# Turning the tiles of an expert loop two ahead of their up products, with three turned tiles kept

## The chip, the cores and the metric

The kernel runs on one core of a Trainium2 chip. The metric is the device time of one execution in microseconds (us). Engines are named as the profile names them: PE is the matrix engine (PEld its weight loads), DVE the vector engine, ACT the scalar engine, POOL the gpsimd engine, SP the sync engine, which here only issues DMA transfers.

## The reference

The program runs two layers over 16 sequences of 128 tokens of 128 numbers. Each layer is a mixing step (attention in the first, weighted pooling in the second) and then a mixture of experts. The change lies in the experts of the second layer, which compute, cut to what matters:

```python
scores = softmax(x @ gate_w.T)                 # 2048 tokens, 8 experts
topk_w, topk_i = top_k(scores, 2)              # two experts for each token
topk_w = topk_w / (topk_w.sum(-1) + 1e-20) * 2.5
g = silu(x @ w_gate[e]) * (x @ w_up[e])        # 128 -> 176
expert_out = g @ w_down[e]                     # 176 -> 128
y = sum over the two experts of topk_w * expert_out
out = x_in + y + shared_swiglu(x)
```

The kernel doesn't compute all eight experts for all tokens. It sorts the 4096 pairs of token and expert into 40 tiles of 128 rows, each tile of one expert, and computes these.

## The kernel before, in words

Everything is float32. Every engine has its own list of instructions, written out by hand in the order in which it runs, and semaphores tie the lists together. The last phase of the program is a loop over the 40 tiles (`TILES1`), fully unrolled on every engine. A tile j passes through these steps:

1. **Load**, SP, line 576. The 128 rows of the tile come from device memory into slot j % 8 of a ring of eight (`xt1`, `RING1 = 8`). A row holds 128 numbers, the place where its result goes and its gate. From tile 8 on, SP first waits on `y1_sent` of the slot: the result of tile j - 8, which still uses the places in that slot, must have landed.
2. **Turn**, PE, line 1096 (`turn_tile1`). The tile is transposed into PSUM bank j % 2.
3. **Copy**, DVE, line 1901 (`turned1`). The turned tile is copied from that bank into an on-chip buffer, `xT1`; there are two of these.
4. **Up**, PE, line 1103 (`up1`). One product, in two passes, gives the gate half and the up half, 352 columns, of the tile's expert. It waits on `xT1_ready`, which the copy raises. The wait stands on a small register instruction (shown as ISA below) that works out which expert's weights to read.
5. **Silu**, ACT, line 1323, and **hidden**, DVE, line 1907 (`hidden1`): gate half through silu, times the up half.
6. **Turn of the hidden tile**, PE, line 1111 (`turn_hidden1`), and its copy, ACT, line 1328.
7. **Down**, PE, lines 1120 and 1121 (`down1`).
8. **Result**, DVE, line 1915 (`result1`): times the gate, into a ring of eight output buffers.
9. **Scatter**, POOL, line 744: an indirect DMA sends the 128 rows to their places in device memory. Its landing raises `y1_sent`.

In round j, PE runs up(j), turn(j+1), the hidden turn of j-1 and down(j-2), in this order; DVE runs copy(j+1), hidden(j) and result(j-2). A waiting instruction holds up all that stands behind it on its engine. After the loop SP reads the results back in four blocks (line 581), DVE adds each token's two results and the shared part (lines 1931 and 1933), and SP writes the output (line 594).

Of the kernel before, what the change touches and what calls it, by code (L numbers as in the profile page):

```python
# [13 lines left out]
P = 128  # L14
# [22 lines left out]
E1, F1 = 8, 176  # L37
# [5 lines left out]
TILES1 = B * P * 2 // P + E1  # L43
# [14 lines left out]
def attention_moe_kernel(nc, a, out, xs0_dram, ys_dram, xs1_dram, ys1_dram):  # L58
    ctx = ExitStack()
    with ctx:  # L60
        def sb(name, shape, dt=F32):
            return ctx.enter_context(nc.sbuf_tensor(name, shape, dt))

        def bank(name):
            return ctx.enter_context(nc.psum_tensor(name, [P, 512], F32))

        def sem(name):
            return ctx.enter_context(nc.semaphore(name))

        banks = [bank(f"bank{i}") for i in range(8)]  # L70
# [50 lines left out]
        wgu1 = sb("wgu1", [P, E1, 2 * F1])  # L121
# [97 lines left out]
        part = lambda n, m=1: late[:, W * n:W * (n + m)]  # L219
# [46 lines left out]
        hsh = [part(11 + c) for c in range(NS1)]  # L266
        xt1 = [late[:, 16 * W + RW * r:16 * W + RW * (r + 1)] for r in range(RING1)]
        yb1 = [late[:, 16 * W + RW * RING1 + P * r:16 * W + RW * RING1 + P * (r + 1)] for r in range(RING1)]
        xT1 = [part(22)[:, P * i:P * (i + 1)] for i in range(2)]
        ht1 = [spare[:, 1024 + 256 * i:1280 + 256 * i] for i in range(2)]  # L270
        hT1 = [spare[:, 1536 + 256 * i:1792 + 256 * i] for i in range(2)]
        sg1 = [spare[:, 2048 + 256 * i:2048 + 256 * i + F1] for i in range(2)]
# [113 lines left out]
        xT1_ready = sem("xT1_ready")  # L386
        gu1_in_ps = sem("gu1_in_ps")
# [360 lines left out]
        def _(pe):  # L748
# [197 lines left out]
            with pe.Fori(1, nr) as n:  # L946
                for r in ring:
                    j = RING * n + r
# [137 lines left out]
            def expert(j):  # L1086
                if words[j // 8] is None:
                    words[j // 8] = pe.value_load(words1[0:1, j // 8:j // 8 + 1], min_val=0, max_val=8 ** 8 - 1)
                return (words[j // 8] // 8 ** (j % 8)) % 8

            def turn_tile1(j):
                r = j % RING1
                pe.wait_ge(xt1_in[r], 16 * (j // RING1 + 1))
                if j >= 2:
                    pe.wait_ge(xT1_ready, j - 1)
                pe.transpose(banks[j % 2][:, 0:P], xt1[r][:, 0:P], ident[:, :]).then_inc(xT1_in_ps, 1)  # L1096

            def up1(j):
                e = expert(j)
                pe.wait_ge(xT1_ready, j + 1)  # L1100
                if j >= 2:
                    pe.wait_ge(ht1_ready, j - 1)
                pe.matmul(banks[2 + j % 2][:, 0:2 * F1], xT1[j % 2][:, :], wgu1[:, bass.ds(e, 1), :].rearrange("p o f -> p (o f)"),  # L1103
                          start=True, stop=True).then_inc(gu1_in_ps, 1)

            def turn_hidden1(j):
                pe.wait_ge(ht1_ready, j + 1)
                if j >= 2:
                    pe.wait_ge(hT1_ready, j - 1)
                for c in range(2):  # L1110
                    m = pe.transpose(banks[4 + j % 2][:, c * P:(c + 1) * P], ht1[j % 2][:, c * P:(c + 1) * P], ident[:, :])
                m.then_inc(hT1_in_ps, 1)

            def down1(j):
                e = expert(j)
                pe.wait_ge(hT1_ready, j + 1)
                if j >= 2:
                    pe.wait_ge(yb1_ready, j - 1)
                y = banks[6 + j % 2][:, 0:P]
                pe.matmul(y, hT1[j % 2][:, 0:P], wda1[:, bass.ds(e, 1), :].rearrange("p o d -> p (o d)"), start=True, stop=False)  # L1120
                pe.matmul(y, hT1[j % 2][:, P:2 * P], wdb1[:, bass.ds(e, 1), :].rearrange("p o d -> p (o d)"), start=False, stop=True).then_inc(y1_in_ps, 1)

            pe.wait_ge(plan1_ready, 1)
            pe.wait_ge(shared_in, NB)
            turn_tile1(0)
            for j in range(TILES1 + 2):
                if j < TILES1:
                    up1(j)
                if j + 1 < TILES1:
                    turn_tile1(j + 1)  # L1130
                if 0 <= j - 1 < TILES1:
                    turn_hidden1(j - 1)
                if j >= 2:
                    down1(j - 2)
# [196 lines left out]
        def _(dve):  # L1331
            v = nc.vector
# [509 lines left out]
            def bound_blocks():  # L1842
                cx.link(v.tensor_reduce(most1[:, :], ntf1[:, 0:NB - 1, :], AX_X, ALU.max))
                cx.link(v.tensor_tensor(upto1[:, :, :], ntf1[:, NB - 1, :].unsqueeze(1).broadcast_to([P, NB - 1, E1]),
                                        most1[:, :].unsqueeze(2).broadcast_to([P, NB - 1, E1]), ALU.min))
                cx.link(v.tensor_reduce(bound1[:, :], upto1[:, :, :], AX_X, ALU.add))
                v.tensor_copy(bounds1[:, :], bound1[:, :]).then_inc(bounds1_ready, 1)
# [48 lines left out]

            def turned1(j):
                dve.wait_ge(xT1_in_ps, j + 1)
                if j >= 2:
                    dve.wait_ge(gu1_in_ps, j - 1)  # L1900
                v.tensor_copy(xT1[j % 2][:, :], banks[j % 2][:, 0:P]).then_inc(xT1_ready, 1)  # L1901

            def hidden1(j):
                dve.wait_ge(silu1_done, j + 1)
                if j >= 2:
                    dve.wait_ge(hT1_in_ps, j - 1)
                v.tensor_tensor(ht1[j % 2][:, 0:F1], sg1[j % 2][:, :], banks[2 + j % 2][:, F1:2 * F1], ALU.mult).then_inc(ht1_ready, 1)

            def result1(j):
                r = j % RING1  # L1910
                dve.wait_ge(y1_in_ps, j + 1)
                if j >= RING1:
                    dve.wait_ge(y1_sent[r], 16 * (j // RING1))
                dve.wait_ge(xt1_in[r], 16 * (j // RING1 + 1))
                v.tensor_scalar(yb1[r][:, :], banks[6 + j % 2][:, 0:P], xt1[r][:, P + 1:P + 2], None, ALU.mult).then_inc(yb1_ready, 1)  # L1915

            turned1(0)
            for j in range(TILES1 + 2):
                if j + 1 < TILES1:
                    turned1(j + 1)  # L1920
                if j < TILES1:
                    hidden1(j)
                if j >= 2:
                    result1(j - 2)
                if j == RING1:
                    bound_blocks()
# [56 lines left out]
```

## Time and profile before

| What | Value |
|---|---|
| Time, median of 3 runs | 412.18 us (409.5 to 414.72) |
| Profiled execution, its own time | 411.84 us |
| Its span, first to last instruction | 410.1 us |
| PE busy | 353.7 us (86%) |
| DVE, ACT, POOL busy | 269.6, 243.9, 190.6 us |

The span and the busy times are of one profiled execution. The difference between its time and its span, 1.74 us, lies before the first and after the last instruction. The tile loop takes the last sixth of the span, from 329.8 to 396.7 us on PE and DVE.

### The profile page before, as it was taken

How to read it: one execution, taken by the hardware profiler on the slowest of the kernel's cores; microseconds unless marked ns; L12 is line 12 of the kernel's file. 1: busy time of each engine (PE TensorE's matmuls, PEld its weight loads, DVE VectorE, ACT ScalarE, POOL GpSimd, SP SyncE). 2: the span in 40 equal slices, each digit the busy share in tenths (PEclk: the TensorE clock that was granted, in tenths of full speed). 3: DMA queues.
4: the chain of work that ended last, by engine and by line, in shares of the span. 5: the costliest groups of instructions: out<-in, count | busy, mean ns of one | idle time of the engine just before them, and what ended most of it. 6: DMA issues, size and time to landing. Idle time of an engine off the chain costs nothing.

```text
span 410.1 us, 10395 instructions
## 1 busy us (share of the span) xinstructions
PE 353.7 (86%) x2765; PEld 270.0 (66%) x2765; DVE 269.6 (66%) x1133; ACT 243.9 (59%) x743; POOL 190.6 (46%) x273
## 2 busy tenths in 40 slices
PE   4999989899999955999999996399986879999950
PEld 4676766577777624889999995155573556777740
DVE  4576878788888884675665565668558345565552
ACT  2599979699999943555665552358765124444420
POOL 5422245244453346545545555116737416666650
PEclk9999999899999985999999999589999999999995
DMA  7505999689899025668757662421101122322255
GB/s 158 98 16 195 378 279 239 165 220 237 205 193 209 16 60 148 175 160 213 201 166 196 181 194 67 139 66 40 54 28 53 46 53 70 86 80 75 82 177 154
DMA packets 61073, 57.16 MB, mean 139 GB/s; under 512 B 6042, under 2 KB 49703, under 8 KB 60768
## 3 DMA queue, kind: packets, MB, share of 16 engines
q1 hardware_dynamic: 56288, 48.10, 45.5%
q0 software_dynamic: 4736, 8.47, 6.4%
q8 instruction: 22, 0.36, 0.4%
q14 instruction: 27, 0.22, 0.2%
HBM read 36.12 MB, written 21.73 MB: 141 GB/s over the span
## 4 chain that ended last, share of the span: by engine, by line
PE 51%; issue 13%; DVE 12%; DMA 12%; POOL 5%; ACT 5%; POOLq 1%; SPq 0%; DVEq 0%; ACTq 0%
PE bank L767 7%; PE bank L896 7%; PE bank L901 6%; PE bank L778 6%; DMA layer_outputs<-w_all 4%; PE bank L792 4%; POOL layer_outputs L744 3%; DMA xfT<-in_xfT_dram 3%; PE bank L1023 3%; DVE mx L1411 2%; DMA w_all<-layer_rows 2%; DMA qexp<-layer_outputs 2%; POOL layer_outputs L702 2%; PE bank L821 1%; PE bank L979 1%
## 5 line engine op out<-in xcount | busy, mean ns | idle before, releaser
L1215 ACT ACTIVATE hT<-bank,w 128x128 f32<-128x128 f32 x176 | 50.7, 367 | 40.0 <-PE bank L896 39.8
L1151 ACT ACTIVATE ps<-bank,ntop 128x128 f32<-128x128 f32 x256 | 71.4, 383 | 3.2 <-DVE ntop L1412 3.1
L744 POOL DMA_INDIRECT layer_outputs<-w_all x40 | 39.6, 990 | 37.0 <-DVE w_all L1915 18.9
L1411 DVE TENSOR_REDUCE mx<-bank 128x4 f32<-128x512 f32 x64 | 43.9, 686 | 16.6 <-PE bank L767 16.3
L896 PE MATMUL bank<-xT,w 128*128 128x128 f32 x352 | 48.9, 283 | 2.5 <-issue 1.2
L896 PEld LDWEIGHTS bank<-xT,w 128*128 128x128 f32 x352 | 44.3, 197 | 4.2 <-issue 4.2
L1160 ACT ACTIVATE pT<-bank 128x512 f32<-128x512 f32 x64 | 39.3, 615 | 8.9 <-PE bank L778 8.9
L778 PE MATMUL bank<-ident,ps 128*128 128x128 f32 x256 | 42.1, 288 | 1.2 <-ACT ps L1151 1.1
L732 POOL DMA_INDIRECT layer_rows<-rows_all,places x32 | 30.8, 964 | 24.1 <-DVE rows_all L1789 10.1
L767 PE MATMUL bank<-qexp 64*128 64x256 f32 x256 | 38.7, 423 | 0.1
L778 PEld LDWEIGHTS bank<-ident,ps 128*128 128x128 f32 x256 | 28.2, 143 | 15.1 <-issue 7.6
L683 POOL DMA_INDIRECT layer_rows<-rows_all,slots x32 | 31.6, 986 | 13.3 <-POOL slots L677 8.4
L1323 ACT ACTIVATE aux<-bank 128x176 f32<-128x176 f32 x40 | 12.7, 317 | 38.9 <-PE bank L1103 38.9
L1103 PE MATMUL bank<-wgu,w_all 128*128 x80 | 34.1, 507 | 1.9 <-DVE w_all L1901 1.5
L702 POOL DMA_INDIRECT layer_outputs<-yb,idx x24 | 23.3, 971 | 24.5 <-DVE yb L1607 21.1
L668 POOL TENSOR_TENSOR qexp<-kA,halfmask 128x256 f32<-128x256 f32 x15 | 9.1, 609 | 53.2 <-DVE kA L1496 53.2
L767 PEld LDWEIGHTS bank<-qexp 64*128 64x128 f32 x256 | 23.6, 198 | 8.4 <-issue 6.6
L702 POOL DMA_INDIRECT layer_outputs<-yb,row_r x20 | 20.0, 999 | 17.5 <-POOL row_r L723 12.0
L1901 DVE COPY w_all<-bank 128x128 f32<-128x128 f32 x40 | 11.7, 291 | 23.7 <-PE bank L1096 23.7
L901 PE MATMUL bank<-w_all,hT 128*128 x192 | 25.5, 276 | 0.5 <-DVEq L1632 0.5
L901 PEld LDWEIGHTS bank<-w_all,hT 128*128 128x128 f32 x192 | 23.3, 192 | 0.8 <-issue 0.7
L1602 DVE COPY xT<-bank 128x128 f32<-128x128 f32 x45 | 12.9, 287 | 10.1 <-PE bank L888 9.8
(329 smaller groups left out, 807.3 us busy)
## 6 DMA issues: line engine op xcount, KB each, us to landing
w<-in_L_ffn_w_dram SPq DMA_DIRECT2D x44, 258.0 KB, 3.2
layer_rows<-fill SPq DMA_DIRECT2D x10, 910.0 KB
w_all<-in_L_ffn_w_dram SPq DMA_DIRECT2D x24, 256.0 KB, 4.6
qexp<-layer_outputs SPq DMA_DIRECT2D x8, 512.0 KB, 4.0
xt<-layer_rows SPq DMA_DIRECT2D x45, 65.0 KB
w_all<-layer_rows SPq DMA_DIRECT2D x40, 65.0 KB, 1.8
xfT<-in_xfT_dram SPq DMA_DIRECT2D x16, 128.0 KB
layer_rows<-fill SPq DMA_DIRECT2D x1, 1560.0 KB, 10.8
```

Of the source, the lines that this page charges most:

```text
L683: g.indirect_dma_start(xs0_dram, bass.IndirectOffsetOnAxis(ap=slots[:, b, k:k + 1], axis=0), rows[k][:, b, :], None).then_inc(scattered_ea ...
L702: g.indirect_dma_start(ys_dram, bass.IndirectOffsetOnAxis(ap=at, axis=0), yb[r][:, :], None, bounds_check=YROWS - 1, oob_is_err=False).the ...
L744: g.indirect_dma_start(ys1_dram, bass.IndirectOffsetOnAxis(ap=xt1[r][:, P:P + 1].bitcast(U32), axis=0), yb1[r][:, :], None, bounds_check=Y ...
L767: m = pe.matmul(psA[2 * pair + half][:, 2 * P * j:2 * P * (j + 1)], qexp[b % 2][at, 2 * pair + j, :], kexp[b % 2][at, :, :].rearrange("p g ...
L778: m = pe.transpose(psA[g][:, j * P:(j + 1) * P], ps[g % 2][:, j, :], ident[:, :])
L896: pe.matmul(banks[c][:, 0:P], w1[r][:, c * P:(c + 1) * P], xT[r % 2][:, :], start=True, stop=True).then_inc(hid_in_ps, 1)
L901: m = pe.matmul(banks[6 + r % 2][:, 0:P], hT[r % 2][:, c, :], w2(c), start=(c == 0), stop=(c == C0 - 1))
L1103: pe.matmul(banks[2 + j % 2][:, 0:2 * F1], xT1[j % 2][:, :], wgu1[:, bass.ds(e, 1), :].rearrange("p o f -> p (o f)"), start=True, stop=Tru ...
L1151: m = s.activation(ps[g % 2][:, t, :], psA[g][:, t * P:(t + 1) * P], ACT.Exp, bias=ntop[:, h:h + 1])
L1160: s.activation(pT[g % 2][:, :], psA[g][:, :], ACT.Identity).then_inc(pT_ready, 1)
L1215: s.activation(hT[r % 2][:, c, :], banks[c][:, 0:P], ACT.Gelu, bias=w1[r][:, F0 + c:F0 + c + 1]).then_inc(gelu_done, 1)
L1411: cm.link(v.tensor_reduce(ofg(mx), view, AX_X, ALU.max, negate=True))
```

## The change

In round j, PE now turns tile j+2 in place of tile j+1, and DVE copies tile j+2. Tiles 0 and 1 are both turned and copied ahead of the first round. The copies go into three `xT1` buffers in place of two; the third lies in room that was already set aside. The copy of tile j waits that the up product of tile j-3 is done (before: j-2). The turned tiles still alternate between the same two PSUM banks, and the ring `xt1` still has eight slots. No instruction is added or removed; lines from 1126 on move down by one.

```diff
-        xT1 = [part(22)[:, P * i:P * (i + 1)] for i in range(2)]
+        xT1 = [part(22)[:, P * i:P * (i + 1)] for i in range(3)]
...
             def up1(j):
...
-                pe.matmul(banks[2 + j % 2][:, 0:2 * F1], xT1[j % 2][:, :], wgu1[:, bass.ds(e, 1), :].rearrange("p o f -> p (o f)"),
+                pe.matmul(banks[2 + j % 2][:, 0:2 * F1], xT1[j % 3][:, :], wgu1[:, bass.ds(e, 1), :].rearrange("p o f -> p (o f)"),
...
             turn_tile1(0)
+            turn_tile1(1)
             for j in range(TILES1 + 2):
                 if j < TILES1:
                     up1(j)
-                if j + 1 < TILES1:
-                    turn_tile1(j + 1)
+                if j + 2 < TILES1:
+                    turn_tile1(j + 2)
                 if 0 <= j - 1 < TILES1:
                     turn_hidden1(j - 1)
...
             def turned1(j):
                 dve.wait_ge(xT1_in_ps, j + 1)
-                if j >= 2:
-                    dve.wait_ge(gu1_in_ps, j - 1)
-                v.tensor_copy(xT1[j % 2][:, :], banks[j % 2][:, 0:P]).then_inc(xT1_ready, 1)
+                if j >= 3:
+                    dve.wait_ge(gu1_in_ps, j - 2)
+                v.tensor_copy(xT1[j % 3][:, :], banks[j % 2][:, 0:P]).then_inc(xT1_ready, 1)
...
             turned1(0)
+            turned1(1)
             for j in range(TILES1 + 2):
-                if j + 1 < TILES1:
-                    turned1(j + 1)
+                if j + 2 < TILES1:
+                    turned1(j + 2)
                 if j < TILES1:
                     hidden1(j)
```

On PE, the round that holds the turn of tile 8, the first tile whose load waits for a landing (`xt1_in0` is the semaphore of slot 0; the register rows of the down product are left out). Before, it is round 7:

```order
L1103 MATMUL bank3<-wgu1,w2_all 128x352
L1096 MATMUL bank0<-ident,w2_all 128x128 [waits xT1_ready,xt1_in0]
L1111 MATMUL bank4<-ident,aux 128x128 [waits hT1_ready,ht1_ready]
L1111 MATMUL bank4<-ident,aux 128x128
L1120 ISA [waits yb1_ready,hT1_ready]
L1120 MATMUL bank7<-wda1,aux 128x128
```

Behind the turn of tile 8 stands the down product of tile 5 (bank 7). After, the turn of tile 8 stands in round 6:

```order
L1103 MATMUL bank2<-wgu1,w2_all 128x352
L1096 MATMUL bank0<-ident,w2_all 128x128 [waits xT1_ready,xt1_in0]
L1111 MATMUL bank5<-ident,aux 128x128 [waits hT1_ready,ht1_ready]
L1111 MATMUL bank5<-ident,aux 128x128
L1120 ISA [waits yb1_ready,hT1_ready]
L1120 MATMUL bank6<-wda1,aux 128x128
```

Behind the turn of tile 8 now stands the down product of tile 4 (bank 6).

On DVE, the start of the loop (L1901 or L1902 is the copy of a turned tile, L1907 or L1908 the hidden product, L1915 or L1916 a result). Before:

```order
L1901 COPY w2_all<-bank0 128x128 [waits xT1_in_ps]
L1901 COPY w2_all<-bank1 128x128 [waits xT1_in_ps]
L1907 TENSOR_TENSOR aux<-aux,bank2 128x176 [waits silu1_done]
L1901 COPY w2_all<-bank0 128x128 [waits gu1_in_ps,xT1_in_ps]
L1907 TENSOR_TENSOR aux<-aux,bank3 128x176 [waits silu1_done]
```

Each copy stands one hidden product behind the one before. After:

```order
L1902 COPY w2_all<-bank0 128x128 [waits xT1_in_ps]
L1902 COPY w2_all<-bank1 128x128 [waits xT1_in_ps]
L1902 COPY w2_all<-bank0 128x128 [waits xT1_in_ps]
L1908 TENSOR_TENSOR aux<-aux,bank2 128x176 [waits silu1_done]
L1902 COPY w2_all<-bank1 128x128 [waits gu1_in_ps,xT1_in_ps]
```

Three copies now stand ahead of the first hidden product; from there on copies and hidden products alternate as before.

## Rows read from the trace of the kernel before

**Rows 1.** Chain that ended last, 325 to 412: shares by line, longest pieces

```profile
by line: issue 20.4%; DMA layer_outputs<-w_all 20.0%; POOL layer_outputs L744 13.9%; DMA w_all<-layer_rows 9.0%; DMA qexp<-layer_outputs 4.5%; PE bank L1103 4.5%; PE bank L1023 3.4%; PE bank L1120 2.7%; PE bank L1096 2.4%; PE bank L1121 2.1
...
336.62 3.47 DMA layer_outputs<-w_all
352.75 3.85 DMA layer_outputs<-w_all
369.89 3.77 DMA layer_outputs<-w_all
384.03 4.21 DMA layer_outputs<-w_all
```

**Rows 2.** The same chain in order of time: start us, us, what

```profile
373.85 1.89 DMA w_all<-layer_rows
...
375.78 0.33 PE bank L1096
...
376.87 0.36 DVE w_all L1915
...
377.99 0.76 POOL layer_outputs L744
```

**Rows 3.** Waits, 325 to 412: who waited for what, us in total, times, longest

```profile
PEld bank L1096 <- DMA w_all<-layer_rows: 4.7, 7, 1.0
PE bank L1096 <- DMA w_all<-layer_rows: 0.9, 3, 0.4
```

**Rows 4.** Timeline, one round: start, us, engine, line, operation [idle before <-releaser]

```profile
359.54 0.85 PE L1103 MATMUL bank<-wgu,w_all 128*128 x2
...
360.23 0.27 PE L1096 MATMUL bank<-ident,w_all 128*128 128x128 f32 x1
...
360.54 0.29 DVE L1901 COPY w_all<-bank 128x128 f32<-128x128 f32 x1 [0.46 <-PE bank L1096]
...
361.07 0.85 PE L1103 MATMUL bank<-wgu,w_all 128*128 x2
```

**Rows 5.** Timeline, the first rounds of the loop

```profile
330.75 0.85 PE L1103 MATMUL bank<-wgu,w_all 128*128 x2 [0.57 <-DVE w_all L1901]
...
332.30 0.85 PE L1103 MATMUL bank<-wgu,w_all 128*128 x2 [0.58 <-DVE w_all L1901]
...
333.10 0.38 PE L1111 MATMUL bank<-ident,aux 128*128 128x128 f32 x2
...
334.83 0.39 PE L1120 MATMUL bank<-wda,aux 128*128 x2
```

**Rows 6.** Timeline, the last up products and the hidden turn after them

```profile
391.56 0.76 PE L1103 MATMUL bank<-wgu,w_all 128*128 x2
...
392.16 0.27 PE L1096 MATMUL bank<-ident,w_all 128*128 128x128 f32 x1
...
392.95 0.85 PE L1103 MATMUL bank<-wgu,w_all 128*128 x2
...
394.58 0.44 PE L1111 MATMUL bank<-ident,aux 128*128 128x128 f32 x2
```

**Rows 7.** Instructions of line 744 (scatter), then of line 576 (load): start to landing

```profile
DMA to landing us min/median/max: 2.1/2.3/4.2
...
DMA to landing us min/median/max: 1.7/1.8/2.9
```

**Rows 8.** Turns alone: stretch, length, PE busy (x), PEld busy (x), PEclk, DMA, GB/s

```profile
342.30:386.40 44.10, 7.86 (x28) 4.08 (x29) 1.00 0.29 81
```

**Rows 9.** DMA queues, 369.9 to 373.7: packets, MB, share; issues, KB, median to landing

```profile
q8 instruction: 1, 0.02, 2.3%
...
w_all<-layer_rows SPq DMA_DIRECT2D x1, 65.0 KB, 2.9
```

**Rows 10.** DMA issues, 356.7 to 369.8, where no q8 packet stands

```profile
layer_outputs<-w_all POOLq DMA_INDIRECT x9, 2.3
```

**Rows 11.** Timeline, POOL alone, the last scatter

```profile
399.76 0.98 POOL L744 DMA_INDIRECT layer_outputs<-w_all  x1 [0.30 <-issue]
```

## The prediction

> **What bounds the kernel now.** I read the chain of work that ended last first, cut to the tile loop and what follows it. Transfers lead it, not PE: by line, 20.0% is scatters of results and 9.0% loads of tiles [rows 1]. Its four longest pieces in the loop are scatters of 3.47 to 4.21 us [rows 1]. Read in order of time, the chain shows a circle. The scatter that POOL started at 369.89 landed 3.77 later. SP then started a load at 373.85, which landed 1.89 later. PE turned the tile at 375.78, DVE finished a result at 376.87 + 0.36 = 377.23, and POOL started the next scatter at 377.99 [rows 1, 2]. That is the ring of eight input slots: a tile's load waits for the landing of the result eight tiles before it.
>
> The waits say how often this holds PE: the turns waited ten times for a load, 5.6 us in all, at most 1.0 at a time [rows 3]. Most of the 40 turns did not wait, so in between something else sets the pace. The timeline of one round shows it. An up product starts at 359.54, the turn of the next tile at 360.23, its copy runs from 360.54 to 360.83, and the next up product starts at 361.07, a round of 1.53 us [rows 4]. Is that PE's work, or the circle up, turn, copy, up? The first round, in which PE has no hidden turn and no down product, is just as long, 330.75 to 332.30, 1.55 us, and the up product is released by the copy [rows 5]. So the copy's circle is as long as a round, and PE's own work is shorter. How much shorter shows near the end, where an up product had been ready early and its weights were in: from 391.56 to the next up product at 392.95, 1.39 us [rows 6].
>
> **What the change removes.** Nothing is taken out or added; 40 turns, copies and up products remain. The copy of tile j+1 is made a round ahead, so up no longer waits for it. That would give 1.53 - 1.39 = 0.14 us a round, 39 rounds, 5.5 us, if PE then set the pace. DVE's list changes only in that each copy stands one step earlier; the copy's new wait, for the up product of j-3, is over long before. The turn's wait for its bank is over too: it needs the copy that the up product just ahead of it has read.
>
> **What it moves.** The turn of tile j+2 takes the place of that of tile j+1, and it carries the wait for the tile's load with it. Behind it on PE stand the hidden turn and the down product of tile j-2; behind its copy on DVE stands that tile's result. So the result of tile j-2 now can't leave before tile j+2 is loaded. Tile j+2 is loaded into the slot of tile j-6. From the result of one tile to the result that waits for it are now four tiles, where it was five (tile j+1, slot of j-7).
>
> The length of the circle, from rows:
> - end of a result to the start of its scatter: 377.99 - 377.23 = 0.76 [rows 2];
> - start of the scatter to its landing: median 2.3, from 2.1 to 4.2 [rows 7];
> - landing to the next load's start: 373.85 - (369.89 + 3.77) = 0.19 [rows 1, 2];
> - the load: median 1.8, from 1.7 to 2.9 [rows 7];
> - its landing to the turn: 375.78 - (373.85 + 1.89) = 0.04 [rows 2];
> - start of a turn that waited to the end of the result behind it: 377.23 - 375.78 = 1.45 [rows 2].
>
> The sum is 6.54 us. Shared by five tiles it is 1.31 us a tile: before, a round of 1.53 hides it, with 5 x 1.53 - 6.54 = 1.1 us to spare in each circle. Shared by four it is 1.64 us a tile, more than the 1.39 of PE and also more than the 1.53 of now. The ring becomes the bound, and its cover is gone.
>
> **The sum.** The 28 turns of tiles 8 to 35 took 44.1 us [rows 8], late transfers included. They are seven circles of four tiles: 7 x 6.54 = 45.8, so +1.7 us.
>
> The start is quicker, as the first eight tiles need no slot back. The hidden turn of tile 0 came at 333.10 [rows 5]; after, it can come 1.63 behind the first up product (392.95 to 394.58 with nothing in its way [rows 6]), at 330.75 + 1.63 = 332.38, 0.7 sooner. From there to the first down product it was 334.83 - 333.10 = 1.73 [rows 5], and no more than PE's whole round of 1.39 is left, 0.34 sooner. Together -1.1 us, and the first scatter, from which the circles start, moves with it.
>
> Late landings are the largest term. Three of the four long scatters start inside the stretch (352.75, 369.89, 384.03), each 1.5, 1.5 and 1.9 us over the median [rows 1, 7], 4.9 in all. Before, 1.1 of each was spare. Now each falls whole on its circle, unless it moves the chain to a neighbouring circle: the up to three turns behind a late one run at 1.39 and not 1.64, and so win back 0 to 0.75. I take the middle, 0.35, three times: 4.9 - 1.0 = +3.9. What the long scatters have in common: while the one at 369.89 was in flight, one packet of 0.02 MB of the queue for instructions, q8, was read, and a load beside it took 2.9 [rows 9]; by the same view the other three had such a packet too. In a stretch of 13 us with none, nine scatters have a median of 2.3 [rows 10]. The program's code is the same length after, so I expect as many.
>
> The Trainium skill, Runtime: NRT & Kernel Launch, section "Instruction fetch mechanics", says that code streams in by blocks of 16 KiB and that the cost of crossing into the next is "mostly hidden". By it the term of 3.9 us would be near zero and the whole near +0.6; the rows above speak against it here, as each such packet stands beside a late landing.
>
> The end: after the last turn that was counted, three more turns and two more rounds' rests lead to the last up product, by the rows 3 x 1.39 to 3 x 1.64 and about 2.0, so 6.2 to 6.9 us. Before it was 392.95 - 386.40 = 6.55 [rows 6, 8]. I take nothing. From the last up product on, both kernels run the same list.
>
> Together -1.1 + 1.7 + 3.9 = +4.5 us: 416.3 against the profiled execution's 411.84, which lies 0.3 below the median of 412.18. On the median, **416.7 us**. The bounds of this case: with late landings half as costly, 414.7; with a load of 2.9 on the chain as well (+1.1) and nothing won back (+1.0), 418.8.
>
> **Rivals.**
> - *The code loads miss the chain.* The circles bind at 6.54, but late landings cost nothing, as they fall on circles that are not the latest. -1.1 + 1.7 = +0.6, **412.8 us**. For it: with four circles, a late one can hide behind another. Against it: all four were on the chain before, when there was still room to spare [rows 1]. The rule of the Trainium skill on code loads, in Runtime: NRT & Kernel Launch, "Instruction fetch mechanics", would give the same time. Chance 0.16.
> - *The transfers run at their quickest.* With 2.1 and 1.7 [rows 7] the circle is 6.24 and seven take 43.7, -0.4; the first scatter lands 1.2 sooner; the end runs at 1.39, -0.3. With the start, -3.0, **409.2 us**. For it: with fewer transfers a microsecond there is less in their way. Against it: the medians were taken where the loop ran at nearly that pace. Chance 0.09.
> - *Every circle meets a late landing.* The circle that I read in the chain took 377.99 - 369.89 = 8.10 us [rows 1, 2]. If all seven do, 56.7 in place of 44.1, less 1.1 at the start: +11.5, **423.7 us**, slower by 2.8%. It decides from a mean circle of (44.1 + 1.1 + 8.2) / 7 = 7.6 us on. Against it: half of the scatters take 2.3 or less [rows 7]. For it: on PE's one list, the latest of four circles holds back all. Chance 0.13.
> - *The change doesn't free the up product*, and the loop runs as before, **412.2 us**. Against it: two turns and three copies now stand ahead of the first hidden product. Chance 0.02.
>
> POOL is no bound: with a scatter ready it started one 0.30 after the last, 0.98 + 0.30 = 1.28 us a tile [rows 11].
>
> **How the numbers follow.** My forecast has 0.60, and 416.7 is its time. The range of 409.5 to 421 us takes in the forecast's bounds, the second case and most of the third, and leaves out the case of late landings everywhere and the quickest part of the third, under 0.2. 2% is about what a measurement of this kernel tells from no change; the runs before spread by as much as 1.3%. Slower by over 2% means over 420.4: the case of late landings everywhere and a little of the forecast, 0.15. Faster by over 2% means under 403.9, which none of the cases reaches, as even the shortest circle leaves 1.56 us a tile: 0.02. The rest, 0.83, is within 2%.
>
> **What would show it.** In the profile after: the waits of up products for the copy are gone, and an up product comes less than 0.2 us after the work ahead of it; the first down product is about 1.1 us sooner; the turns wait for loads not ten times but in most rounds from tile 8 on, and more than 10 us in all; the 28 turns take 47 to 51 us; the chain holds more of scatter, load, turn and result, and less of copy and up. If the turns wait no more than before, the circle is shorter than I make it, and the 5.5 us of the copy come back: then the prediction is wrong by its main step. If the stretch is near 46 us, only the term of the late landings was too large.

## The result, and the profile after

| | Before | After |
|---|---|---|
| Time, median of 10 runs | 412.35 us (409.5 to 415.32) | 418.87 us (414.5 to 425.54) |
| Profiled execution, span | 410.1 us | 416.5 us |
| Ratio of the times, with its 95% interval | | 1.0133 (1.0084 to 1.0182) |

The ratio leaves out runs in which the chip was disturbed; it makes +5.5 us, from 3.5 to 7.5. The change made the kernel slower, by less than 2%.

In the profile of the changed kernel the waits come first (waiter, what it waited for, us in total, times, longest), as in [rows 3]:

```profile
PEld bank L1096 <- DMA w_all<-layer_rows: 15.9, 22, 1.5
PE bank L1096 <- DMA w_all<-layer_rows: 4.4, 11, 0.9
...
PE bank L1103 <- DVE w_all L1902: 0.4, 1, 0.4
```

Both kinds of line, PEld and PE, count the same turn: its weight load (PEld) and its product (PE) wait for the same landing. So 22 turns waited 15.9 us for loads, where before 7 turns waited 4.7 [rows 3]. The sums over both lines, 20.3 and 5.6 us, count 11 and 3 of these waits twice; the ten times of the prediction are seven turns. The up products waited for a copy once, at the very first tile. The chain that ended last, by line and with its longest scatters, answers to [rows 1]:

```profile
by line: DMA layer_outputs<-w_all 22.7%; issue 13.8%; DMA w_all<-layer_rows 13.5%; PE bank L1103 5.2%; POOL layer_outputs L744 4.3%; DMA qexp<-layer_outputs 4.3%; PE bank L1120 3.9%; PE bank L1111 3.5%; PE bank L1096 3.4%; PE bank L1023 3.3
...
357.27 3.87 DMA layer_outputs<-w_all
373.31 3.12 DMA layer_outputs<-w_all
```

Loads rose from 9.0% to 13.5% of it, scatters from 20.0% to 22.7%; the stretches along POOL's own list fell from 13.9% to 4.3%. One circle of that chain, in order of time, answers to [rows 2]:

```profile
365.38 2.34 DMA layer_outputs<-w_all
...
367.91 1.74 DMA w_all<-layer_rows
...
369.70 0.33 PE bank L1096
...
370.82 0.36 DVE w_all L1916
...
371.94 0.66 POOL layer_outputs L744
```

From the start of one scatter to the start of the scatter four tiles on it took 371.94 - 365.38 = 6.56 us, 1.64 us a tile. The timeline of PE answers to [rows 4 to 6]: the first up product, the first down product, two up products with no wait between them, and the last.

```profile
334.50 0.85 PE L1103 MATMUL bank<-wgu,w_all 128*128 x2 [0.44 <-DVE w_all L1902]
...
337.44 0.39 PE L1120 MATMUL bank<-wda,aux 128*128 x2
...
354.58 0.76 PE L1103 MATMUL bank<-wgu,w_all 128*128 x2
...
355.94 0.76 PE L1103 MATMUL bank<-wgu,w_all 128*128 x2
...
399.42 0.76 PE L1103 MATMUL bank<-wgu,w_all 128*128 x2
```

Where no load is late, a round takes 355.94 - 354.58 = 1.36 us. The first down product came 2.94 us after the first up product (before: 334.83 - 330.75 = 4.08 [rows 5]). The 28 turns of tiles 8 to 35 (stretch, length, PE and PEld busy with counts, granted clock, DMA share, GB/s) answer to [rows 8]:

```profile
343.60:391.60 48.00, 8.49 (x28) 3.93 (x29) 1.00 0.26 74
```

48.0 us, where it was 44.1. From the first to the last up product it is 399.42 - 334.50 = 64.9 us, before 392.95 - 330.75 = 62.2 [rows 5, 6]. So the loop explains 2.7 us of the 6.4 between these two spans: 2.4 less ahead of the turn of tile 8, 3.9 more in the 28 turns, 1.2 more behind them. Its start, 334.50 in place of 330.75, brings the rest, and that lies in code that the change does not touch: between 48 and 65 us, in the attention, this execution fell 3.4 us behind. The row of that slice after (columns as above, all engines):

```profile
50.00:60.00 10.00, 7.96 (x60) 5.56 (x59) 5.54 (x26) 6.71 (x22) 2.33 (x3) 0.73 1.08 272
```

and before:

```profile
50.00:60.00 10.00, 8.48 (x88) 6.05 (x87) 7.65 (x34) 7.80 (x26) 3.94 (x5) 1.00 1.08 273
```

The granted clock is 0.73 on the mean, part of the slice at the lower of its two levels (1.2 and 2.4 GHz); ahead of the fall PE had waited 2.04 us for an input load, in the execution before 1.52. One pair of profiles was thus not enough to say what the loop costs.

### The profile page after: what moved, and what is told of

Its sections match the earlier page's. It is cut to its first block, busy times and chain, and to the rows that moved or that the text cites. A ratio compares the mean times of both kernels' runs of the same rounds, so it can differ in the third digit from the quotient of the medians.

```text
span 416.5 us, 10394 instructions
## 1 busy us (share of the span) xinstructions
PE 356.1 (85%) x2765; PEld 268.6 (65%) x2765; DVE 269.1 (65%) x1133; ACT 243.9 (59%) x743; POOL 190.5 (46%) x273
## 4 chain that ended last, share of the span: by engine, by line
PE 54%; DMA 13%; DVE 13%; issue 8%; ACT 5%; SPq 5%; POOL 1%; POOLq 1%; DVEq 0%; ACTq 0%
PE bank L896 8%; PE bank L901 7%; PE bank L767 6%; PE bank L778 6%; DMA layer_outputs<-w_all 5%; PE bank L792 4%; DMA w_all<-layer_rows 3%; DMA xfT<-in_xfT_dram 3%; PE bank L1023 3%; DVE mx L1412 2%; PE bank L964 1%; PE bank L821 1%; PE bank L1103 1%; PE bank L845 1%; PE bank L1014 1%
## 5 line engine op out<-in xcount | busy, mean ns | idle before, releaser
L896 PEld LDWEIGHTS bank<-xT,w 128*128 128x128 f32 x352 | 44.1, 197 | 4.5 <-issue 4.4
L778 PE MATMUL bank<-ident,ps 128*128 128x128 f32 x256 | 43.0, 293 | 1.2 <-ACT ps L1152 1.1
L1103 PE MATMUL bank<-wgu,w_all 128*128 x80 | 31.1, 471 | 1.7 <-DVE aux L1908 0.9
L1902 DVE COPY w_all<-bank 128x128 f32<-128x128 f32 x40 | 11.6, 291 | 25.4 <-PE bank L1096 25.3
L1329 ACT ACTIVATE aux<-bank 128x256 f32<-128x256 f32 x40 | 15.3, 383 | 9.9 <-PE bank L1111 9.4
```

What stands on the lines that cost most here:

```text
L778: m = pe.transpose(psA[g][:, j * P:(j + 1) * P], ps[g % 2][:, j, :], ident[:, :])
L896: pe.matmul(banks[c][:, 0:P], w1[r][:, c * P:(c + 1) * P], xT[r % 2][:, :], start=True, stop=True).then_inc(hid_in_ps, 1)
L1103: pe.matmul(banks[2 + j % 2][:, 0:2 * F1], xT1[j % 3][:, :], wgu1[:, bass.ds(e, 1), :].rearrange("p o f -> p (o f)"), start=True, stop=Tru ...
```

## The experiments

The loop is given below as the time from the first to the last up product, read from each timeline.

| Kernel | Slots | Tiles in a circle | Loop, us | Median time, us | Ratio to before |
|---|---|---|---|---|---|
| before (two profiles) | 8 | 5 | 62.2, 64.2 | 412.35 | 1 |
| three buffers alone | 8 | 5 | 60.8 | 412.74 | 0.9994 (0.9953 to 1.0034) |
| before, ten slots | 10 | 7 | 59.4 | 409.94 | 0.9948 (0.9911 to 0.9984) |
| before, five slots | 5 | 2 | 128.3 | 479.21 (one run) | |
| after (three profiles) | 8 | 4 | 64.9, 69.6, 66.9 | 418.87 | 1.0133 (1.0084 to 1.0182) |
| after, turn last in the round | 8 | 5 | 61.5 | 413.13 | 1.0024 (0.9994 to 1.0054) |
| after, nine slots | 9 | 5 | 57.1 | 406.82 | 0.9862 (0.9805 to 0.9918) |
| after, ten slots | 10 | 6 | 55.3 | 404.85 | 0.9816 (0.9775 to 0.9857) |
| after, ten slots, turn last | 10 | 7 | 54.1 | 403.99 | 0.9794 (0.9733 to 0.9855) |

**More slots for the changed kernel.** Theory: the ring of slots is the bound, as the result of a tile now stands behind the load four tiles on. Rival: the new order costs by itself.

```diff
-RING1 = 8
+RING1 = 10
```

(The diff is cut to its main line. Ten slots also need four more semaphores, so two older ones that were done with are used again, and the waits ahead of the read-back go over all ten slots; so it is in all kernels below with nine or ten slots.)

> The changed kernel with ten input slots in place of eight, so that the result of a tile and the result that waits for its slot are six tiles apart, not four. If the ring of slots is the bound (my theory), a circle of 6.5 us gives 1.09 us a tile and PE's own 1.39 us a round is left: first to last up product 54 to 56 us (after: 64.9; before: 62.2), waits of turns for loads under 2 us (after: 20), a time near 404 us, 2% under before. If the added time came from something else that the new order does on PE or DVE (rival), the loop stays near 65 us and the time near 418. If late landings cost as much with room to spare, about 4 us come back and the time is near 408.

Measured: 404.85 us, a loop of 55.3 us. The waits of the turns for loads:

```profile
PEld bank L1096 <- DMA w_all<-layer_rows: 2.8, 3, 1.8
```

It is 2.8 us in three turns in place of 15.9 in 22, more than the 2 I expected. With two more slots the same order is 14 us faster, so the rival falls: what the order cost, it cost through the ring. With nine slots:

> The changed kernel with nine slots: the result that waits for a slot is five tiles behind, as in the kernel before, and the copy is made ahead. By the circle (my theory), 6.5 us for five tiles is 1.31 us a tile, below PE's 1.39, with 0.4 us to spare: late landings still cost about 1 us each. First to last up product 56 to 59 us, a time of 406 to 409 us, between eight slots (418.9) and ten (404.9) and much nearer to ten. If what counts is the room for late landings and not the number of tiles in the circle (rival), nine stands halfway, near 412.

Measured: 406.82 us, a loop of 57.1 us, as the circle says and not halfway. It has five tiles in a circle like the kernel before, and it is 1.4% faster than that. The waits that are left, 5.4 us in nine turns, fit the small room for late landings:

```profile
PEld bank L1096 <- DMA w_all<-layer_rows: 5.4, 9, 1.0
```

**More slots for the kernel before.** The same edit, in the old order.

> The kernel before with ten slots. If the ring costs it only the ten late loads (my theory), the loop goes to the pace of the copy's circle, 39 rounds of 1.52 us: first to last up product 59 to 60 us (before: 62.2), no waits of turns for loads, a time near 409.5 us, 0.7% under before. Against the changed kernel with ten slots it then lacks the gain of the copy made ahead, about 5 us. If up products did not wait for the copy but for PE's own work (rival), both kernels with ten slots take the same time.

Measured: 409.94 us, a loop of 59.4 us, 39 rounds of 1.52; no turn waited for a load. So the late loads cost the kernel before about 2.3 us (412.27, its median beside this run, less 409.94), and the copy made ahead is worth 409.94 - 404.85 = 5.1 us where the ring does not bind (the term was 5.5).

**Fewer slots for the kernel before**, to see the circle by itself.

```diff
-RING1 = 8
+RING1 = 5
```

> The kernel before with five slots: results and the results that wait for their slots are two tiles apart. It measures the circle: if it is 6.5 us (my theory), a tile takes 3.3 us, first to last up product is 118 to 128 us (before: 62.2) and the time near 472 us. If the transfers are quicker when fewer are under way (rival), the circle is shorter: at 5.5 us the loop takes about 102 us and the time is near 452.

Measured: 479.21 us in one run, 7 more than I expected, and a loop of 128.3 us, just past the long end. One circle in its chain, two tiles:

```profile
379.87 0.33 PE bank L1096
...
382.08 2.26 DMA layer_outputs<-w_all
...
384.54 1.80 DMA w_all<-layer_rows
...
386.38 0.33 PE bank L1096
```

From turn to turn this is 386.38 - 379.87 = 6.51 us, with the transfers as quick and no quicker than in the full loop, though half as many are under way. The rival falls. Over the whole loop a circle was longer: the 28 turns of tiles 8 to 35 took 97.1 us, 6.9 for two tiles. PE was busy for 76.9 of the 128.3 us, and its granted clock was 0.87 on the mean of the loop, where it was 1.00 in the kernel before. From 362 to 413 us, where it stayed at 1.00, all circles but two took 6.5 to 6.7 us; those two, of 7.0 and 7.1, hold loads of 2.3 us, each with a q8 packet beside it. Where the clock fell, most circles took 6.9 to 7.6 us.

**The turn at the end of its round**, eight slots.

```diff
-                if j + 2 < TILES1:
-                    turn_tile1(j + 2)
                 if 0 <= j - 1 < TILES1:
                     turn_hidden1(j - 1)
                 if j >= 2:
                     down1(j - 2)
+                if j + 2 < TILES1:
+                    turn_tile1(j + 2)
```

(The diff is cut: the copy on DVE moves likewise, behind the result.)

> The changed kernel, eight slots, with the turn of tile j+2 at the end of its round on PE, behind the down product of j-2, and its copy on DVE behind the result of j-2. Then the result that waits for a slot is five tiles behind again, as before, and the copy is still made ahead. If the waits behind the turn are the cause (my theory), the circle is 6.5 us and one up product (0.7), 7.2 for five tiles, 1.44 us a tile: first to last up product 56 to 60 us, waits of turns for loads about 5 us, a time of 406 to 410 us. If turning two ahead costs by itself, wherever the turn stands (rival), the time stays near 418.

Measured: 413.13 us, a loop of 61.5 us. This took away the whole loss, so where the turn stands decides and not that it is early. But the gain I expected, a time of 406 to 410 us, did not come. The chain shows one reason:

```profile
357.93 0.33 PE bank L1096
358.25 0.82 PE bank L1103 x2
...
359.78 0.36 DVE w_all L1916
```

From a turn that waited to the end of the result behind it, it is now 2.21 us, with the next up product in between, where it was 1.45 [rows 2]: a circle of 7.3, and so 1.46 us a tile with no room at all for a late landing. That is little more than the 7.2 I had expected. The 28 turns took 44.7 us where 28 x 1.46 are 40.9; a load on the chain, at 367.41, took 3.69 us, 1.9 over the median, and what the other 1.9 are is not shown. The turns waited 4.4 us:

```profile
PEld bank L1096 <- DMA w_all<-layer_rows: 4.4, 8, 1.1
```

**Ten slots and the turn last.**

> Ten slots, and the turn of tile j+2 last in its round on PE, its copy last on DVE. The circle is 7.5 us by the run with eight slots and this order, for seven tiles, 1.07 us a tile: PE's own 1.37 to 1.39 us a round is left and late landings are covered. First to last up product 53.5 to 55 us, a time of 403 to 405 us, the same as the changed kernel with ten slots (404.85) or 1 us less. If the order within the round costs by itself (rival: an up product right behind its tile's neighbour's turn), it is 2 us or more above that.

Measured: 403.99 us, a loop of 54.1 us, no waits for loads. It is the fastest version, 2.1% under before, and not clear of the changed kernel with ten slots. Here no turn waits, and against the kernel before with ten slots the copy made ahead is worth 409.94 - 403.99 = 5.95 us, 5.3 of it in the loop.

**One part alone: three buffers, the old order.** The diff is that of the change without the lines that move the turn and the copy.

> One part of the change alone: three buffers for turned tiles, and the order of the kernel before. A copy stands in DVE's list where it stood, and the wait that goes was long over, so nothing should move: first to last up product 62 us, a time of 412.3 us, within 0.5%. If the third buffer lets copies run ahead by itself (rival), the loop is shorter by up to 5 us.

Measured: 412.74 us, a loop of 60.8 us. The time did not move.

**The changed kernel again**, for the part ahead of the loop.

> The changed kernel once more, for a second profile: in the first one the loop was 2.7 us longer than before, first to last up product, while the median of ten runs was 5.5 to 6.5 us longer, and 3.4 us had been added in the attention, where the granted clock fell. If the change costs by its loop alone (my theory), this profile has a loop of 65 to 68 us and a start of the loop near 330 to 331 us. If the change also lengthens the part ahead of the loop (rival), the loop starts near 334 us again.

Measured: 420.05 us in the median, a ratio of 1.0143 (1.0097 to 1.0189). The first up product stands at

```profile
330.79 0.85 PE L1103 MATMUL bank<-wgu,w_all 128*128 x2 [0.44 <-DVE w_all L1902]
```

as in the kernel before (330.75), and the loop took 69.6 us, above the 68 that I expected at most. So the fall in the attention belonged to that execution, not to the change. In this one the scatter of tile 0 landed late, and one later on:

```profile
335.52 4.04 DMA layer_outputs<-w_all
...
374.97 3.67 DMA layer_outputs<-w_all
```

PE then waited 3.2 us for the load of tile 8, and behind that wait the granted clock fell: it was 0.87 on the mean from 342 to 353 us, where it was 1.00 throughout the loop of the first profile. So a part of the 69.6 is the clock.

> The changed kernel once more, for a third profile. The two so far have a loop of 64.9 and 69.6 us. By the circle (seven of 6.5 us and up to three late landings) it is again 64 to 70 us.

Measured: a loop of 66.9 us, with a granted clock of 1.00 and the first up product at 330.88. The three loops have a mean of 67.1 us.

> The kernel before once more, for a second profile of it: first to last up product 61 to 63 us (62.2 in the first), late scatters at tiles 10, 21 and 30 again.

Measured: a loop of 64.2 us, 1.2 over what I expected. Of the 2.0 above the first profile, 1.7 were there at the first down product, 5.8 us after the first up product, where it was 4.1. The granted clock was 0.61 on the mean of these 5.8 us, where it was 1.00 in the first profile, and an up product took 1.53 us there in place of 0.85. The 28 turns took 44.0 us, as in the first profile. The late scatters beside q8 packets were tiles 0, 11, 20 and 31.

**Are late scatters due to the code that is read beside them?** To move PE's code against the tiles, products that nobody reads are put ahead of the first layer's experts:

```diff
             pe.wait_ge(w_l1, 16 * 5)
+            for n in range(32):
+                pe.matmul(banks[6][:, n:n + 1], ident[:, :], ident[:, n:n + 1], start=True, stop=True)
```

> The kernel before with 32 products of one column added on PE ahead of the first layer's experts, into a bank that is free there; their results are read by nobody. They move all later PE code on by 128 or so instructions. In the kernel before, the packets of the queue q8 and the late scatters stand at tiles 0, 10, 21 and 30. If they are blocks of PE's code, and the scatters in flight beside them are late for that (my theory), both move by some five tiles, to about 5, 15, 26 and 36, and scatters 10, 21 and 30 take 2.3 us. If the late ones go by the number of scatters (rival), they stay at 10, 21 and 30. The time stays within 1% of before.

Measured: the scatters of tiles 5, 15 and 25, each the longest under way when a q8 packet was read, took 3.4 to 4.5 us. Tile 16, right behind 15, took 3.3, and tile 32, with no q8 packet beside it, 3.0. The fourth block comes at the end, beside tiles 36 and 37, and tells nothing: tiles 34 to 37 are late here, but in the kernel before tiles 35 to 37 took 3.0 to 3.6 us too, without a packet, while the results are read back. Two of the late ones are the longest of the chain in the loop:

```profile
356.91 3.41 DMA layer_outputs<-w_all
...
372.22 4.48 DMA layer_outputs<-w_all
```

A q8 packet stands beside the second (queues, 369.6 to 375.0):

```profile
q8 instruction: 1, 0.02, 1.8%
```

and scatter 21, late in the kernel before, landed in 2.2 us (its line alone, start to landing):

```profile
DMA to landing us min/median/max: 2.2/2.2/2.2
```

Tiles 10 and 30 took 2.4 and 2.5. The late ones moved with PE's code; the rival, a count of scatters, falls. What exactly a block of code takes from a scatter is not shown, and not every block takes something: with ten slots and the turn last, scatter 20 had been under way for 1.1 us when a q8 packet was read at 364.17, and took 2.26. With five slots no scatter had been under way for more than 0.2 us when a packet came, and none was late before the read-back; two loads beside packets took 2.3 in place of 1.8. The time was wrong in my expectation: 424.58 us, a ratio of 1.0338 (1.0228 to 1.0448), as the products stood where PE was waited for (below). The loop itself took 61.8 us.

## Why the prediction was right

- **The copy's wait goes.** 1.53 us a round was to become 1.39 where nothing else binds; it became 1.36 to 1.37. With ten slots the gain came out, 5.1 us, and 5.95 with the turn last.
- **The ring becomes the bound.** 6.54 us for four tiles; 6.56 in the chain after, and 6.5 to 6.7 with five slots where the granted clock was 1.00. Taking the tie away, by slots or by the place of the turn, took the loss away. This was the step that the forecast hung on.
- **The start**, -1.1 us: 2.94 in place of 4.08. Behind it the scatter of tile 0, which the prediction left as late as it was (3.47 [rows 1]), took 2.38 in the first profile, 4.04 and 2.48 in the next two, so that the turn of tile 8 came 2.4, 0.7 and 2.3 us sooner after the first up product.
- **The circles and the late landings**, +1.7 and +3.9, so 28 turns of 49.7 us: 48.0 in the first profile, 50.7 and 49.6 in the next two, a mean of 49.4. Seven circles of 6.54 are 45.8, so 2.2 to 4.9 us are over. In the first profile two late scatters on the chain, of 3.87 and 3.12, make it up, 2.4 over the median of 2.3. The second has 2.88 and 3.67 there, but also the fall of the clock; that the mean comes out so near to the forecast is in part luck.
- **The rule on code blocks.** The Trainium skill, Runtime: NRT & Kernel Launch, section "Instruction fetch mechanics", calls the crossing into the next block "mostly hidden". For the scatter that had been under way longest when a block was read, the traces of the kernel before and of the one with PE's code moved do not agree: 3.4 to 4.5 us in place of 2.3, tiles 36 and 37 left aside. What the crossing costs PE itself these runs do not show.
- **The end**, taken as nothing: this term was mis-sized. From the turn of tile 36 to the last up product it was 6.5 us before and 7.7 after (8.0 and 7.9 in the other two). The last three turns, which I had put at 4.2 to 4.9 us, by PE's pace or the clean circle's, took 5.5 to 5.9; the two rounds' rests were 2.1 to 2.2, near the 2.0 I had put.
- **The sum**, +4.5: the loops are 67.1 in the mean of three, 63.2 in the mean of two before, +3.9. One of each had a fall of the clock; without these two it is 65.9 against 62.2, +3.7. The times say +5.5 (3.5 to 7.5). Of the rivals, the clean circles (412.8) and the quickest transfers (409.2) are out, as is the one in which up still waits. That every circle meets a late landing did not happen in a whole loop.

## What to carry to other kernels

When a ring of buffers is refilled after a round trip (result out, landed, next load in), divide the length of that round trip by the number of tiles between a result and the result that must wait for its slot; below that time per tile nothing else helps. Moving a step earlier on an engine that works in order moves its wait ahead of everything behind it, and so takes one tile out of that number; give the ring a slot for each round that you move. Here the move with two more slots was worth 1.8%, of which the slots alone gave 0.5%, and without them it cost 1.3%.

## What the runs showed of the hardware that was not expected

- 64 passes of one column on PE, each with its own weight load, took 13.8 us ahead of the first layer's experts, 0.22 us a pass, with a granted clock of 0.50 in that stretch; I had taken the place for idle. They put the first up product of the tile loop 12.1 us later than in the first profile of before, 342.85 us.
- With five slots, half as many transfers were under way, and neither was quicker: in the median a scatter took 2.3 us and a load 1.8, as in the kernel before [rows 7]. At the traffic of this loop their time did not hang on how many were under way.
- A q8 packet (0.02 MB) was read about once in ten tiles, whatever the pace: every 14 to 17 us in the kernel before, every 33 to 35 us with five slots.
- The granted clock of PE fell inside the loop in three of these executions (means over the loop of 0.95, 0.98 and 0.87). An up product of 0.85 us took 1.53 us in such a stretch.
